# Softmax maxima as two rows of the query stack, copied SBUF to SBUF, in place of a selecting matmul

### What does this kernel compute?

```python
x = x + xattn0(layernorm(x), ctx, ctx, mask, ...)   # 16 heads
x = x + ffn0(layernorm(x), ...)                     # 8 experts, 2 chosen
x = x + xattn1(layernorm(x), ctx, ctx, ...)         # 16 heads, no mask
x = x + ffn1(layernorm(x), ...)                     # 32 experts, 4 chosen, and a shared one

# in each attention
scores = einsum('bhqd,bhkd->bhqk', q, k) / sqrt(...)
probs = softmax(scores, axis=-1)
attn = einsum('bhqk,bhkd->bhqd', probs, v)
```

### What does the change do?

In both layers the two unused rows of the query stack now hold the high and low parts of the negative maxima, and the matching rows of the key stack hold ones (they were set to 1.0 before as well). VectorE no longer splits the maxima ahead of the transpose: TensorE transposes the maxima of 8 heads as they are, VectorE splits the 8 transposed rows from PSUM into `MT`, and SyncE copies each part from `MT` (8 partitions of 256 elements) into one partition of `QS`, SBUF to SBUF, two transfers per part. The matmuls of `shift` contract over 67 rows in place of 65. The selecting matmul, `SEL`, ScalarE's copy into `MT` and the scratch tensor in memory are gone. The wait ahead of heads 0 and 8 is for the transfers in place of ScalarE's copy.

```diff
-THROUGH_MEMORY = False
+ROWS_OF_MAXIMA = (0, 1)
...
+    in_rows = l in ROWS_OF_MAXIMA
...
             def maxima(b, u, part):
 
                 sp.wait_ge(max_split, b * 4 + part * 2 + 2)
-                sp.dma_start(md[bass.ds(b, 1), part].rearrange("o a h t -> h (o a) t"), MT[:, part].bitcast(fp32))\
-                    .then_inc(max_stored, 16)
-                sp.wait_ge(max_stored, b * 32 + part * 16 + 16)
-                sp.dma_start(QS[u][ROW_MAX:STACK, part * HH:(part + 1) * HH].rearrange("a h t -> a (h t)").bitcast(fp32),
-                             md[bass.ds(b, 1), part].rearrange("o a h t -> (o a) (h t)")).then_inc(max_loaded[part], 16)
+                for low in (0, 1):
+                    sp.dma_start(QS[u][ROW_MAX + low:ROW_MAX + low + 1, part * HH:(part + 1) * HH].bitcast(fp32),
+                                 MT[:, part, low].bitcast(fp32)).then_inc(max_loaded[part], 16)
...
             def batch(b, u):
                 if exists(b, 1):
                     load(b + 1, 1 - u, 1)
-                if THROUGH_MEMORY and exists(b, -1):
+                if in_rows and exists(b, -1):
                     maxima(b, u, 1)
                 if exists(b, 1):
                     load_v(b + 1, 1 - u)
...
                 if exists(b, 2):
                     load(b + 2, u, 0)
-                if THROUGH_MEMORY and exists(b, 1):
+                if in_rows and exists(b, 1):
                     maxima(b + 1, 1 - u, 0)
...
             def turn_maxima(b, u, part):
-                if THROUGH_MEMORY:
+                if in_rows:
                     pe.wait_ge(reduced, b * H + (part + 1) * HH + 2)
...
-                nc.tensor.matmul(bank[:], SEL[:, h % HH], MT[:, h // HH].unsqueeze(1).broadcast_to([P, TB, S]),
-                                 start=not masked, stop=False)
-                rows = ROW_PAD + 1
+                if not in_rows:
+                    nc.tensor.matmul(bank[:], SEL[:, h % HH], MT[:, h // HH].unsqueeze(1).broadcast_to([P, TB, S]),
+                                     start=not masked, stop=False)
+                rows = STACK if in_rows else ROW_PAD + 1
                 for kt in range(TB):
                     last = nc.tensor.matmul(bank[:, kt], KS[u][0:rows, h, kt * P:(kt + 1) * P], QS[u][0:rows, h],
-                                            start=False, stop=kt == TB - 1)
+                                            start=in_rows and not masked, stop=not masked and in_rows or kt == TB - 1)
...
-                        if THROUGH_MEMORY:
-                            pe.wait_ge(max_loaded[h // HH], b * 16 + 16)
+                        if in_rows:
+                            pe.wait_ge(max_loaded[h // HH], b * 32 + 32)
...
                 if exists(b, -1):
 
-                    dve.wait_ge(max_stored, b * 32 + part * 16 - 16)
+                    dve.wait_ge(max_loaded[part], b * 32)
                 rows = ps_m[0:HH, 0:S]
                 nc.vector.tensor_copy(MT[:, part, 0], rows).then_inc(max_split, 1)
...
-                        if THROUGH_MEMORY and h in TURN_MAXIMA:
+                        if in_rows and h in TURN_MAXIMA:
                             split_turned(b + 1, TURN_MAXIMA[h])
                         for n in units(h):
                             reduce(b + 1, 1 - u, n)
-                            if n % HH == HH - 1:
+                            if not in_rows and n % HH == HH - 1:
                                 split_maxima(b + 1, 1 - u, n // HH)
...
-                    if exists(b, 1) and h in TURN_MAXIMA:
+                    if not in_rows and exists(b, 1) and h in TURN_MAXIMA:
                         copy_maxima(b + 1, TURN_MAXIMA[h])
```

More of the change, by code:

```diff
@@ L526, in attention @@
     ps_y = ps_o[:, 0].rearrange("p (t d) -> p t d", t=TB)
-    md = p.scratch(f"md{l}", [B, 2, 2, HH, S], fp32)
     X = c["x"]
@@ L536, in attention @@
     max_copied, maxima_set = p.sem(f"max_copied{l}"), p.sem(f"maxima_set{l}")
-    max_stored = p.sem(f"max_stored{l}")
     max_loaded = [p.sem(f"max_loaded{l}{part}") for part in (0, 1)]
@@ L778, in _ @@
             pe.wait_ge(stacks_set, 4)
-            if not THROUGH_MEMORY:
+            if not in_rows:
                 pe.wait_ge(maxima_set, 2)
```

### Where does the old version spend its time?

The page is one execution under the profiler, slowest core; times in us unless marked ns, Lnnn a source line. Parts: engine busy times, 40 slices in busy tenths (PEclk is TensorE's granted clock), DMA queues, the critical chain, the costliest instruction groups (busy, mean ns, idle before and its releaser), DMA issues. The chain is left out here.

```text
span 1304.8 us, 22622 instructions
## 1 busy us (share of the span) xinstructions
PE 982.8 (75%) x6193; PEld 790.9 (61%) x6194; DVE 712.5 (55%) x2070; ACT 455.2 (35%) x928; POOL 450.4 (35%) x421
## 2 busy tenths in 40 slices
PE   3918999999455999990252999888509999999561
PEld 2816778786343666670241777666308999998561
DVE  3536555654421666655773567787523555554464
ACT  1402444445000444440020444445205555554310
POOL 1062010001170111116718003344445555553776
PEclk9968999999697999996585789999758999999785
DMA  6869677770297122213135656462127766662343
GB/s 204 296 148 185 146 162 173 194 200 33 70 366 266 53 65 64 62 44 90 58 127 81 95 87 122 97 120 74 46 97 240 220 210 204 211 222 80 91 125 117
DMA packets 132462, 180.84 MB, mean 139 GB/s; under 512 B 14960, under 2 KB 112696, under 8 KB 129328
## 3 DMA queue, kind: packets, MB, share of 16 engines
q1 hardware_dynamic: 104464, 137.08, 40.3%
q0 software_dynamic: 9216, 24.93, 6.0%
q10 hardware_dynamic: 18720, 18.10, 4.2%
HBM read 109.00 MB, written 71.30 MB: 138 GB/s over the span
## 5 line engine op out<-in xcount | busy, mean ns | idle before, releaser
L852 DVE TENSOR_REDUCE neg_max<-ps_s 128x2 f32<-128x512 f32 x256 | 171.8, 688 | 144.4 <-PE ps_s L689 142.7
L996 ACT ACTIVATE probs<-ps_p 128x512 f32<-128x512 f32 x256 | 151.8, 597 | 155.3 <-PE ps_p L717 151.0
L689 PE MATMUL ps_s<-k_stack,q_stack 65*128 65x256 f32 x512 | 135.2, 363 | 35.3 <-DMA q_stack<-qd 29.4
L713 PE MATMUL ps_p<-neg_max_t,one_head 128*128 128x512 f32 x256 | 135.7, 530 | 0.2 <-ACT probs L996 0.2
L689 PEld LDWEIGHTS ps_s<-k_stack,q_stack 65*128 65x128 f32 x512 | 98.3, 216 | 45.3 <-issue 28.7
L1197 POOL TENSOR_TENSOR m_rstd<-m_var,minus_half 128x2 f32<-128x2 f32 x16 | 11.4, 713 | 310.0 <-DVE m_var L1191 310.0
L2007 POOL TENSOR_TENSOR m_w_low<-m_w,m_w_high 128x1024 fp32r<-128x1024 f32 x32 | 77.1, 2410 | 107.4 <-ACT m_w_high L2052 107.3
L717 PEld LDWEIGHTS ps_p<-q_stack,k_stack 65*128 65x128 f32 x512 | 100.7, 197 | 15.2
L717 PE MATMUL ps_p<-q_stack,k_stack 65*128 65x256 f32 x512 | 104.5, 286 | 0.0
L1639 ACT ACTIVATE ht<-ps_m0ht,m_ln 128x128 f32<-128x128 f32 x160 | 60.2, 457 | 71.7 <-PE ps_m0ht L1610 71.7
L1692 POOL TENSOR_TENSOR h_rstd<-h_var,minus_half 128x1 f32<-128x1 f32 x40 | 21.7, 542 | 167.6 <-DVE h_var L1671 167.6
(11 more groups left out here) (248 smaller groups left out, 2474.5 us busy)
## 6 DMA issues: line engine op xcount, KB each, us to landing
m_w<-in_m_w SPq DMA_DIRECT2D x96, 256.0 KB, 3.4
k_stack<-kd SPq DMA_DIRECT2D x96, 128.0 KB, 3.7
q_stack<-qd SPq DMA_DIRECT2D x96, 128.0 KB, 5.6
slots_in<-zero_row SPq DMA_DIRECT2D x8, 1280.0 KB, 9.0
kd<-k_parts SPq DMA_DIRECT2D x32, 256.0 KB, 3.2
vd<-v_ones SPq DMA_DIRECT2D x16, 512.0 KB, 4.6
qd<-q_parts SPq DMA_DIRECT2D x32, 256.0 KB, 2.5
v<-vd SPq DMA_DIRECT2D x16, 512.0 KB, 5.3
```

Of the source, the lines that this page charges most:

```text
L689: last = nc.tensor.matmul(bank[:, qt], QS[u][0:ROW_PAD + 1, n, qt * P:(qt + 1) * P], KS[u][0:ROW_PAD + 1, n], start=not masked, stop=not m ...
L713: nc.tensor.matmul(bank[:], SEL[:, h % HH], MT[:, h // HH].unsqueeze(1).broadcast_to([P, TB, S]), start=not masked, stop=False)
L852: nc.vector.tensor_reduce(NMAX[u][:, :, n], ps_s[n % 2][:], AX.X, ALU.max, negate=True).then_inc(reduced, 1)
L996: nc.scalar.activation(PT[:, h % NP], ps_p[h % 2][:], ACT.Exp).then_inc(probs_done, 1)
```

### How long did it take before?

| what | value |
|---|---|
| time, median of 3 runs | 1303.76 us (1300.43 to 1306.07) |
| the profiled execution's own time | 1306.49 us |
| its span | 1304.8 us |
| TensorE matmul, busy | 982.8 us, 75% of the span |
| VectorE, busy | 712.5 us, 55% |
| ScalarE, busy | 455.2 us, 35% |
| GpSimd, busy | 450.4 us, 35% |
| selecting matmul (L713), busy | 135.7 us, 256 of 530 ns |
| matmuls of keys by queries (L717), busy | 104.5 us, 512 of 286 ns |
| exponentials (L996), busy | 151.8 us, 256 of 597 ns |

### What did the forecast say?

The prediction took TensorE to pace the first attention, with SyncE's DMA queue next, and VectorE to stand next in the second. Its terms, -50 - 25 + 4 = -71 us, gave 1233 us, range 1212 to 1258.

### Faster or slower?

Slower: a run takes 2.5% more time than it did.

The changed kernel takes 1338.64 us (median of 4, 1332.04 to 1343.14) against 1304.91 us of the kernel before beside it: a ratio of 1.025, 95% interval 1.0222 to 1.0278. It is slower by 34 us where 71 us less were forecast.

What follows compares the result with a forecast made beforehand.

Steps and rivals of the forecast that it cites:

- The selecting matmul costs 580 ns per head, all of it on the path: First attention: TensorE sets the pace, so removing the selecting matmul takes 9.3 us off each batch of 27.7 us.
- the forecast gain in the first attention, 50 us: First attention: a batch falls to 21.4 us, a gain of 6.3 us, 50 us over eight batches.
- The next limit of the first attention is SyncE's queue of transfers: First attention: SyncE's DMA queue, 20.0 us of each 27.7 us batch, limits next; with 1.4 us of gaps, 21.4 us.
- A batch of the second attention shrinks by 3.1 us, since VectorE stands next: Second attention: VectorE, idle only 3.8 us per batch before the maxima reductions, limits the gain to 3.1 us, 25 in all.
- VectorE's longer splitting: Second attention: VectorE splits four rows of 256 elements from PSUM instead of four narrow ones, allowed 0.7 us more.
- 2 us each, at the start of each stage: Start of each attention stage: the first shift waits for a transfer instead of ScalarE's copy, 4 us lost in all.
- The strongest way to the other side: Late queued maxima stall first-stage batches to about 29 us; VectorE, tied to transposes, takes second-stage gain: about 1320 us; slower 0.06.

### Why was the prediction wrong?

The main cause of the measured outcome, 1338.64 us against 1304.91 us, is two losses in the second attention, which grew from 194.8 to 234.2 us between its first and last exponential: TensorE lost its full clock when the selecting matmul was gone (19.2 us where that loss stood alone), and VectorE was made to stand still for TensorE's transposes (the tie: 17.2 us where that stood alone, of which 7.6 fell in one batch whose clock had dropped to 0.74, so this share is in part the clock's too). Each is shown by a run of its own: with an overwritten matmul of 512 columns added per head in layer 1 the clock came back and the kernel took 1313.9 us; with VectorE splitting the maxima ahead of the transpose as before (the early split), but still no selecting matmul, it took 1311.86 us; with both, 1291.03 us, faster than the kernel before, and the second attention took 194.7 us.

**"The selecting matmul costs 580 ns per head, all of it on the path": mis-sized, and the first step that failed.** Issued twice per head in layer 0 of the kernel before, it cost 31.5 us in 128 heads, 0.246 us each. The 580 ns are the time from the start of one matmul to its end, and the next starts long before that. The trace of before says so, in two ways. TensorE's four next largest groups of 160 to 300 us, with the 47.0 us of the selecting matmul, sum to 186.7 us in a window of 140:

```profile
L689 PE MATMUL ps_s<-k_stack,q_stack 65*128 65x256 f32 x160 | 45.5, 377 | 0.0
L717 PE MATMUL ps_p<-q_stack,k_stack 65*128 65x256 f32 x162 | 32.1, 280 | 0.0
...
L686 PE MATMUL ps_s<-mask_qk,identb 128*128 128x512 bf16 x80 | 31.3, 391 | 0.0
L711 PE MATMUL ps_p<-mask_kq,identb 128*128 128x512 bf16 x80 | 30.8, 385 | 0.0
```

And its timeline (start, duration) has one head's selecting matmul at 211.55 and the next at 212.71 us, a head of shift and score in 1.16 us; in the changed kernel, below it, two shifts start 0.94 us apart. The difference, 0.22 us, is the price:

```profile
211.55 0.58 PE L713 MATMUL ps_p<-neg_max_t,one_head 128*128 128x512 f32 x1
211.96 0.40 PE L717 MATMUL ps_p<-q_stack,k_stack 65*128 65x256 f32 x2
212.20 0.39 PE L686 MATMUL ps_s<-mask_qk,identb 128*128 128x512 bf16 x1
212.24 0.59 PE L689 MATMUL ps_s<-k_stack,q_stack 65*128 65x256 f32 x2
212.67 0.39 PE L711 MATMUL ps_p<-mask_kq,identb 128*128 128x512 bf16 x1
212.71 0.58 PE L713 MATMUL ps_p<-neg_max_t,one_head 128*128 128x512 f32 x1
```

```profile
212.82 0.58 PE L715 MATMUL ps_p<-q_stack,k_stack 67*128 67x256 f32 x2
213.25 0.39 PE L683 MATMUL ps_s<-mask_qk,identb 128*128 128x512 bf16 x1
213.28 0.59 PE L686 MATMUL ps_s<-k_stack,q_stack 65*128 65x256 f32 x2
213.72 0.39 PE L708 MATMUL ps_p<-mask_kq,identb 128*128 128x512 bf16 x1
213.76 0.59 PE L715 MATMUL ps_p<-q_stack,k_stack 67*128 67x256 f32 x2
```

At 0.246 us a head the forecast gain in the first attention, 50 us, could have been 31.5 us, an estimate that takes a matmul removed to be worth what a matmul added cost.

The Trainium skill ("Trainium Kernel Development and Optimization", Performance Expectations) warns of something near: matmul busy time is a bad metric for how close a kernel is to its roofline, because matmuls are pipelined. The trace agrees that they overlap: 0.246 us of pace against 0.58 us of duration.

**"The next limit of the first attention is SyncE's queue of transfers": false.** After the change that queue was busy for 68.9% in 160 to 300 us, less than the 72.3% before, and TensorE's list of waits in that stretch shows none for a transfer. A batch took 26.0 us (86 heads in 140 us) where 21.4 were forecast. TensorE still set the pace: it was busy for 132.0 of the 140 us at a clock of 1.00, and its matmul had been worth 3.9 us a batch (16 of 0.246 us) and not 9.3. The tie came on top: VectorE stood 17.2 of 140 us at its first split, waiting for the transpose, and TensorE 4.7 us for the split. Counted between first exponentials, a batch of the middle of this stage (batches 3 to 7) took 27.9 us before, 26.3 with the change, and 25.3 with VectorE splitting ahead of the transpose; the stage took 209.4, 203.6 and 194.4 us.

So 15 of the 31.5 us were gained at best. Part of the rest lies in the first batch, which took 23.1 us before, 27.0 with the change and 26.1 with the early split. Why the middle batches gained 2.6 us each, and not 3.9, is not settled.

**"A batch of the second attention shrinks by 3.1 us, since VectorE stands next": false, it grew by 5.9 us, to 30.8.** VectorE's longer splitting was counted as work (0.7 us a batch), but not as an order: its program now stops at heads 9 and 15 until TensorE has come to its transpose. The wait was 19.8 us in 160, and TensorE in turn waited 7.0 us for the reductions behind it, 3.8 before. With the matmul added, this tie made the second attention 211.9 us, 17 us more than without it; in the four middle batches that kept their clock near full it cost no more than 2.3 us together, the rest at the two ends of the stage and in the batch that lost its clock.

**"2 us each, at the start of each stage": too small.** The first batch grew from 23.1 to 27.0 us and from 20.5 to 27.6 us, with 16 selecting matmuls less in it. The granted clock was lower there (1.00 before and 0.71 after in the first attention, where TensorE was busy for 26.8 of the 27.0 us; 0.73 and 0.50 in the second). Whether the change made it so in the first attention stays open: with the early split and the same layer 0, one trace has 0.50 from 112 to 120 us and another 1.00. The transfers had a part in the second attention: SyncE's program waits for the maxima before it issues the next loads of the stacks, and TensorE waited 3.8 us for those, where it waited for none in the first batch before (first SyncE's line, then TensorE's):

```profile
712.30 7.22 SPq L639 DMA_DIRECT2D q_stack<-neg_max_t  x4
```

```profile
727.92 0.80 PE L686 MATMUL ps_s<-k_stack,q_stack 65*128 65x256 f32 x2 [3.76 <-DMA q_stack<-qd]
```

**The clock was not in the forecast at all.** The prediction took the removed work as time saved and TensorE's clock as given. Windows of 8 us show how it was lost (busy us and count of PE, PEld, DVE, ACT, POOL, then clock, DMA share, GB/s), the kernel before and then the changed one:

```profile
776.00:784.00 8.00, 7.54 (x59) 5.81 (x58) 6.28 (x19) 4.00 (x9) 1.53 (x3) 1.00 0.40 83
784.00:792.00 8.00, 7.70 (x68) 5.88 (x67) 6.50 (x34) 4.36 (x9) 0.00 (x0) 1.00 0.66 100
792.00:800.00 8.00, 6.36 (x48) 5.41 (x48) 7.07 (x30) 3.04 (x6) 1.98 (x3) 0.79 0.54 82
800.00:808.00 8.00, 7.62 (x67) 5.59 (x55) 5.67 (x16) 4.42 (x10) 6.13 (x7) 1.00 0.63 183
```

```profile
776.00:784.00 8.00, 6.87 (x53) 5.24 (x53) 6.99 (x26) 4.69 (x10) 0.91 (x2) 1.00 0.41 99
784.00:792.00 8.00, 6.33 (x54) 4.45 (x56) 5.58 (x23) 3.26 (x6) 0.00 (x0) 0.85 0.54 71
792.00:800.00 8.00, 5.75 (x44) 3.96 (x40) 6.91 (x30) 2.66 (x5) 1.98 (x3) 0.71 0.65 97
800.00:808.00 8.00, 8.00 (x44) 6.50 (x45) 3.66 (x8) 3.02 (x7) 5.88 (x7) 0.50 0.59 170
808.00:816.00 8.00, 8.00 (x40) 5.97 (x39) 5.56 (x23) 3.15 (x6) 2.93 (x4) 0.50 0.34 82
```

Before, TensorE is busy for 6.4 to 7.7 of each 8 us and the clock stays at 1.00 but for one dip. In the changed kernel it is busy for 6.9, 6.3 and 5.8 us in the three windows, the clock falls from 1.00 (2.4 GHz) to 0.50 (1.2 GHz), and then TensorE is busy all the time with fewer instructions (44 matmuls instead of 67 in 800 to 808 us). The busy time alone does not tell when it falls: in the kernel before TensorE was busy for only 5.1 of 8 us in 872 to 880 us, and the clock was 1.00. The engine that had room to spare has become the limit. VectorE's busy time falls from 5.67 to 3.66 us from 800 to 808 us, in which it waits for TensorE's scores. With the early split and no selecting matmul the clock was 0.61 to 0.72 over 760 to 920 us; the added matmul alone brought it to 0.91 to 1.00 over 760 to 880 us, and the kernel from 1311.86 to 1291.03 us. The Trainium skill has the rule ("TensorE: Matmul & The Clock Gate", Part 1: The HAM clock gate): the lower clock is the default state, and activity releases the throttle. The runs agree: 128 matmuls more, a higher clock, and 21 us less.

**The strongest way to the other side** named late transfers of the maxima, and VectorE tied to the transposes. The second half was right and was priced too low, as a gain forgone. The first half did not happen as told: in the changed kernel's first attention TensorE's list of waits has none for a transfer of the stacks or the maxima, and only at the start of the second did the transfers hold up loads, by the 3.8 us above. With the transfers and the 67 rows in place and both causes mended the second attention took 194.7 us, as before.

### What carries over to other kernels?

Price a matmul by the distance between starts in a stretch where TensorE never waits, not by its duration: here 0.246 us against 0.58. Before taking work from TensorE, look at whether the engine waits in that stage and what clock it is granted: in a stage that another engine paces, the work taken away may be what keeps the clock up, and the kernel gets slower with less to do. When an instruction moves behind another engine's result, count the stop that it puts into its own engine's order, not only its length; splitting the maxima ahead of the transpose kept that stop out and was worth 27 us here (1338.64 to 1311.86 us), 20 us of it in the second attention, where the clock was low as well.

### What did the runs show of the hardware that was not expected?

TensorE's clock fell to 1.2 GHz in a stage in which no single wait of TensorE was long: the longest that the changed kernel's list of waits shows between 760 and 830 us is 1.3 us.

```profile
PE ps_m L1220 <- DVE neg_max_t L860: 2.0, 2, 1.3
```

And it stayed there while TensorE was busy for 8.00 of 8 us, from 800 to 816 us (busy by modelled ends, as the profile counts it); in the next 8 us it was 0.93, and then 0.50 again. A matmul whose result is overwritten paid for itself twice: 1338.64 to 1313.9 us with the tie, 1311.86 to 1291.03 us without it.
